# An adaLN transformer block on 8 cores: a new order of the first loads and of the modulation products

## The chip, the cores and the metric

The kernel runs on all 8 NeuronCores of one Trainium2 chip. Each core takes 2 of the 16 batch elements and holds all weights; the cores don't talk to each other. The metric is the device time of the slowest core in microseconds: 392.28 us is the median of three runs of the kernel before (391.99 to 392.55).

## The reference, cut to what matters

For each batch element there are 1024 tokens of 256 channels, 16 heads of 16 channels, and a hidden width of 704.

```python
mod = (silu(c) @ w_mod).reshape(B, 6, 1, 256)            # six rows of 256 for each batch element
sa, ca, ga, sb, cb, gb = mod[:, 0], ..., mod[:, 5]
ga = (2 * (ga >= 0) - 1) * maximum(abs(ga), 0.25)        # gb in the same way
h = layernorm(x) * (1 + ca) + sa
x = x + ga * (causal_attention(h @ w_attn + b_attn) @ w_proj + b_proj)
h = layernorm(x) * (1 + cb) + sb
x = x + gb * fp4_linear(silu(fp4_linear(h, w_gate)) * fp4_linear(h, w_up), w_down)
```

`fp4_linear` rounds both operands to a 4-bit grid, in blocks of 16 with a scale each, ahead of the product. Attention is float32, its softmax is causal over 1024 keys.

## The kernel before, in words

**Stages.** One core works on 2 elements of 1024 tokens. A half of an element is 512 tokens. For each half `front` (lines 237 to 270) loads x, takes the layernorm statistics on VectorE (`ln1_stats`), the power on GpSimd, the normalised x on ScalarE (`ln1`), transposes on TensorE (`h_T`), scale and shift by the modulation's columns (line 1238), a split of the result in two float32r parts, and the products q, k (`qk`) and v (`v`). SyncE's DMAs copy the parts of q and k into the stacked places `qst` and `kst` (`stack`). `attention` then runs over 4 groups of 4 heads and blocks of 128 keys: `scores` on TensorE, the exponential on ScalarE (line 1279), the causal mask on GpSimd (line 1093), `values` on TensorE into the one bank `psY`. `pair` and `tile` are the second half of the block: projection, second layernorm, FP4 rounding, gate, up, down.

**Order.** Each engine's order is written by hand: the table `ORDER` (lines 56 to 80) has a string for each engine, and a letter names a stage (lines 36 to 54); the units of a stage come in the order in which `add` made them. `Order.run` only looks that no stage stands ahead of what it needs. An engine runs its string in order, and what waits blocks all behind it. Letters at the start of TensorE's string: T is `h_T`, q `qk`, m `mod_rows`, j `w_proj`, V `v`, o `rows_T`, s `scores`, v `values`.

**PSUM.** TensorE's products into `psW` take three banks in turn (lines 671 to 709); a product waits until the last reader of its bank is through. `psS` is for scores and `psY` for values. At the start, both also hold small setup results (lines 600 to 605): the transposed condition, the modulation's first two rows as columns, the other four (`ps_late`), a transposed table (`ps_row_mods`) and the projection's bias.

**The setup around the change.** SyncE issues c, x, w_mod's first 512 columns, b_attn, b_proj, w_attn, w_mod's other 1024 columns, w_proj, the second half of x, then w_gate and w_up (`late_loads`); all go to one queue. w_mod lies in `prob`, the memory of the exponentials, so the first exponential (line 1276) waits for `mod_rows`, the 16 products of lines 1701 to 1706. The first scores and the first values wait for `ROWS_OPS` (lines 1790 and 1807), which VectorE's `rows_T` gives: TensorE's `mod_rows`, `w_proj`, VectorE's `mod_rows`, TensorE's `rows_T` and VectorE's copy lie ahead of it. GpSimd clears memory (lines 1057 to 1061) ahead of its first stage; line 1057 zeroes pads of `raw_ffn`, line 1060 half of `kst`, line 1061 `qst`. A float32 product is two instructions in the profile, which is why 16 products show as 32.

## Time and profile before

| What | Value |
|---|---|
| median of 3 runs | 392.28 us |
| the profiled execution, its own time | 391.59 us |
| its span on the slowest core (core 2) | 389.7 us |
| spans of the 8 cores | 385.3 to 389.7 us |
| TensorE (PE) busy | 338.6 us, 87% |
| VectorE (DVE) busy | 278.2 us, 71% |
| ScalarE (ACT) busy | 252.4 us, 65% |
| GpSimd (POOL) busy | 205.9 us, 53% |

Busy shares are means over stages with different limits. The first 37 us are a chain of single steps with TensorE idle or on small products. From 40 to 120 us the exponentials keep ScalarE busy for most of the time, and from 120 us on TensorE is busy nearly throughout. The last 50 us are the second half's chain of rounding, transposes and products. A row of the timeline merges neighbouring instructions of one form; its second number is their time together. PEld is the load of weights into TensorE, which overlaps PE. SPq rows are DMA issues: their length is the issue alone, and "to landing" is counted from the issue's start.

### The profile page before, as it was taken

The numbers are of one execution on the slowest core, as the hardware profiler recorded it, in microseconds if no ns is written. First come the engines' busy times: TensorE is split into PE (matmuls) and PEld (weight loads), VectorE is DVE, ScalarE is ACT, GpSimd is POOL, SyncE is SP. The second block draws the span as 40 slices with busy tenths as digits, with TensorE's granted clock in tenths as the row PEclk, the third lists the DMA queues.
The fourth block names the chain that finished last, engine by engine and source line by source line (L and its number), as shares of the span: only waits on it lengthen the run. The fifth ranks groups of instructions, "written<-read, shape, count | busy, mean of one in ns | idle before, by whom it ended". The sixth has DMA issues, their size and how long they took to land. (4 is left out here: it accounts for less than half of the span.)

```text
span 389.7 us, 7802 instructions; the slowest of 8 cores (385.3 to 389.7 us)
## 1 busy us (share of the span) xinstructions
PE 338.6 (87%) x2591; PEld 228.4 (59%) x2591; DVE 278.2 (71%) x542; ACT 252.4 (65%) x390; POOL 205.9 (53%) x323
## 2 busy tenths in 40 slices
PE   0589879899989999999999999899999889757982
PEld 0578434445535465667557767566776657656851
DVE  5532478578676884835979958897998598887860
ACT  1614978999979998956867787655847665222320
POOL 8601355604054628664995686686584466461620
PEclk9996989999999999999999999999999999986997
DMA  7938463524445013435324420001011001100001
GB/s 187 303 82 180 92 152 76 109 61 87 138 111 176 1 23 75 82 67 137 72 45 98 114 61 12 5 27 37 9 32 46 2 9 35 31 0 27 3 0 63
DMA packets 27573, 27.95 MB, mean 72 GB/s; under 512 B 8678, under 2 KB 19588, under 8 KB 27524
## 3 DMA queue, kind: packets, MB, share of 16 engines
q1 hardware_dynamic: 27524, 27.36, 28.5%
q8 instruction: 23, 0.38, 0.4%
q14 instruction: 26, 0.21, 0.2%
HBM read 10.30 MB, written 2.11 MB: 32 GB/s over the span
## 5 line engine op out<-in xcount | busy, mean ns | idle before, releaser
L1279 ACT ACTIVATE prob<-psS 128x1024 f32<-128x1024 f32 (+2 forms) x160 | 146.2, 941 | 32.7 <-PE psS L1795 19.6
L1093 POOL TENSOR_SCALAR_AFFINE_SELECT prob<-prob 128x128 f32<-128x128 f32 (+1 forms) x176 | 66.9, 407 | 66.0 <-ACT prob L1279 65.5
L1752 PE MATMUL psW<-wgu,xqT 128*128 128x352 f32 x384 | 76.7, 347 | 9.8 <-DVE tanh_g L1569 6.2
L1815 PE MATMUL psY<-prob,v_ones 128*17 128x256 f32 (+1 forms) x960 | 80.2, 429 | 5.3 <-POOL prob L1093 5.0
L1752 PEld LDWEIGHTS psW<-wgu,xqT 128*128 128x128 f32 x384 | 64.7, 199 | 18.6 <-issue 10.1
L1795 PE MATMUL psS<-qst,kst 64*128 64x256 f32 (+1 forms) x480 | 64.3, 355 | 2.3 <-ACT prob L1279 1.8
L1795 PEld LDWEIGHTS psS<-qst,kst 64*128 64x128 f32 x480 | 36.3, 185 | 43.2 <-issue 24.5
L1815 PEld LDWEIGHTS psY<-prob,v_ones 128*17 128x17 f32 x960 | 18.5, 96 | 37.2 <-POOL prob L1093 14.1
L844 DVE SCALAR_TENSOR_TENSOR arena<-arena,by_blocks 128x704 f32<-128x704 f32 (+1 forms) x30 | 31.6, 1053 | 1.0
L1752 PE MATMUL psW<-hT,wqkv 128*128 128x512 f32 x96 | 28.6, 439 | 2.8 <-DVE hT L1478 2.8
L1150 POOL TENSOR_TENSOR arena<-arena,h_scales 128x64 f32<-128x64 f32 (+1 forms) x30 | 26.6, 886 | 2.4
L1752 PE MATMUL psW<-wdown,hqT 128*128 128x256 f32 x204 | 27.1, 285 | 0.0
L854 DVE SCALAR_TENSOR_TENSOR arena<-step,arena 128x704 f32<-128x704 bf16 (+1 forms) x22 | 20.3, 921 | 9.1 <-ACT step L849 9.0
L1752 PEld LDWEIGHTS psW<-wdown,hqT 128*128 128x128 f32 x204 | 25.3, 191 | 1.9 <-issue 1.2
L1148 POOL TENSOR_TENSOR arena<-arena,h_step 128x704 f32<-128x704 f32 x15 | 23.3, 1550 | 5.3 <-DVE arena L854 4.6
L839 DVE TENSOR_REDUCE by_blocks<-arena 128x44 f32<-128x704 f32 (+1 forms) x30 | 23.6, 787 | 1.6
L1752 PEld LDWEIGHTS psW<-hT,wqkv 128*128 128x128 f32 x96 | 18.5, 205 | 10.5 <-issue 6.7
L1313 ACT ACTIVATE tanh_g<-psW 128x352 f32<-128x352 f32 x32 | 14.8, 463 | 13.7 <-PE psW L1752 13.7
L833 POOL TENSOR_TENSOR x_res<-x_res,dn_gated 128x256 f32<-128x256 f32 x15 | 12.1, 808 | 21.4 <-DVE dn_gated L1610 21.4
L1569 DVE SCALAR_TENSOR_TENSOR tanh_g<-tanh_g,psW 128x352 f32<-128x352 f32 x32 | 16.5, 517 | 9.7 <-ACT tanh_g L1313 9.3
L1137 POOL TENSOR_SCALAR h_step<-step 128x704 bf16<-128x704 bf16 x15 | 13.6, 909 | 16.7 <-ACT step L849 15.9
L849 ACT ACTIVATE step<-arena 128x704 bf16<-128x704 f32 (+1 forms) x22 | 16.4, 747 | 8.2 <-DVE arena L844 8.1
(150 smaller groups left out, 513.1 us busy)
## 6 DMA issues: line engine op xcount, KB each, us to landing
kst<-parts_k SPq DMA_DIRECT2D x48, 128.0 KB, 2.4
qst<-parts_q SPq DMA_DIRECT2D x48, 128.0 KB, 2.5
x_norm<-x SPq DMA_DIRECT2D x4, 512.0 KB, 5.3
x_res<-x SPq DMA_DIRECT2D x8, 256.0 KB, 3.0
out<-x_res SPq DMA_DIRECT2D x8, 256.0 KB, 2.1
y_all<-y_raw SPq DMA_DIRECT2D x48, 32.0 KB
prob<-w_mod SPq DMA_DIRECT2D x1, 1024.0 KB, 11.0
rows<-mod_dram SPq DMA_DIRECT2D x4, 256.0 KB, 5.1
```

Of the source, the lines that this page charges most:

```text
L839: chain.add(nc.vector.tensor_reduce(amax, by_block(values), AX_X, ALU.max, apply_absolute_value=True)).done()
L844: chain.add(nc.vector.scalar_tensor_tensor(out=by_block(values), in0=by_block(values), scalar=1.0 / BELOW, in1=over_block(inv), op0=ALU.mu ...
L849: return nc.scalar.activation(dst, values, ACT.Abs, scale=TO_STEP)
L854: chain.add(nc.vector.scalar_tensor_tensor(out=values, in0=sizes, scalar=TO_STEP, in1=values, op0=ALU.max, op1=ALU.add))
L1093: ins = nc.gpsimd.affine_select(out=tile, in_=tile, compare_op=ALU.is_ge, fill=0.0, base=0, pattern=[[0, places], [1, P]], channel_multipl ...
L1148: done.add(nc.gpsimd.tensor_tensor(values, values, h_step[:, :], ALU.subtract)).done()
L1150: done.add(nc.gpsimd.tensor_tensor(by_block(dst), by_block(src), over_block(scale), ALU.mult))
L1279: nc.scalar.activation(weights(n, sg, g, kb, r), score_banks(n, sg, g, kb, r), ACT.Exp, scale=D ** -0.5).then_inc(exped, 1)
L1569: nc.vector.scalar_tensor_tensor(out=silu, in0=silu, scalar=1.0, in1=bank(n, "gate", t, s)[:, 0:GUW], op0=ALU.add, op1=ALU.mult).then_inc( ...
L1752: last = nc.tensor.matmul(out_ap, *((a, w) if weight_moves else (w, a)), start=(i == 0), stop=(i == len(todo) - 1))
L1795: last = nc.tensor.matmul(score_banks(n, sg, g, kb, r)[:, t, i * w:(i + 1) * w], kst[rows_of, g, m, kb * P:(kb + 1) * P], qst[rows_of, g, ...
L1815: last = nc.tensor.matmul(psY[j * M:j * M + D + 1, off:off + w], v_ones[:, kb, g * GH + j, :], weights(n, sg, g, kb, r)[:, t, i * w:(i + 1 ...
```

## The change

- The two bias loads are issued ahead of x. `load_x` for the first half issues only x and w_mod's first 512 columns. A new SyncE stage `load_attn` waits until x has landed, then issues w_attn, w_mod's other 1024 columns and w_proj. ScalarE's string begins with `ln1`, and `split_attn` (the high part of w_attn) comes behind it.
- w_mod's 1024 columns (`raw_rows`) lie in `y_all`, the memory of attention's output, and no longer in `prob`. The moves into `y_all` wait for `mod_rows` in turn.
- `mod_rows`, `w_proj` and `rows_T` write to working banks of `psW`, so they take their turn among the three.
- The first scores wait for the bias alone, the first values for the memset of `psY`, which moves from VectorE's `mod_rows` to its `mod_cols`. The first exponential waits for the first two columns' products and the bias.
- The factor 0.5 of silu is no longer an instruction of its own (line 1357), but part of the copy of line 1359.
- GpSimd's memset of `qst` and the two of the pads move into `late_consts`, behind the first `ln1_stats`.
- All five strings of the table are new.

TensorE's order from the first `qk` on, before. `L1752` with `hT,wqkv` is `qk`, with `wqkv,hT` it is `v`; L1705 is `mod_rows`, L1715 `w_proj`, L1721 `rows_T`, L1795 `scores`, L1815 `values`.

```order
L1752 MATMUL psW<-hT,wqkv 128x512 x12
L1705 MATMUL psS<-cond_T,prob 128x2 x16
L1715 MATMUL psS<-bias_cols,wproj 128x1 x4
L1752 MATMUL psW<-wqkv,hT 128x256 x24
L1721 MATMUL psS<-ident,row_cols 20x128
L1795 MATMUL psS<-qst,kst 128x512 x4
L1752 MATMUL psW<-hT,wqkv 128x512 x6
L1795 MATMUL psS<-qst,kst 128x384 x4
L1815 MATMUL psY<-prob,v_ones 17x512 x4
```

The same place now (L1765 is `qk` and `v`, L1808 `scores`, L1717 `mod_rows`, L1727 `w_proj`, L1828 `values`):

```order
L1765 MATMUL psW<-hT,wqkv 128x512 x12
L1765 MATMUL psW<-wqkv,hT 128x256 x24
L1808 MATMUL psS<-qst,kst 128x512 x4
L1717 MATMUL psW<-cond_T,y_all 128x2 x16
L1727 MATMUL psW<-bias_cols,wproj 128x1 x4
L1808 MATMUL psS<-qst,kst 128x384 x4
L1765 MATMUL psW<-hT,wqkv 128x512 x6
L1808 MATMUL psS<-qst,kst 128x256 x4
L1808 MATMUL psS<-qst,kst 128x128 x4
L1828 MATMUL psY<-prob,v_ones 17x512 x4
L1828 MATMUL psY<-prob,v_ones 17x384 x4
L1765 MATMUL psW<-hT,wqkv 128x512 x6
```

`v` moved ahead of `mod_rows` and `w_proj`, and the first scores stand between them. `rows_T` has left this place: it now comes behind the second half's first transposes, which follow the last row shown.

SyncE's order from its first DMA on, before:

```order
L891 DMA prob<-c 2x256
L900 DMA x_norm<-x 128x4x256
L905 DMA prob<-w_mod 128x2x512
L906 DMA prob<-b_attn 6x128
L907 DMA prob<-b_proj 2x128
L908 DMA x_res<-w_attn 128x2x768
L909 DMA prob<-w_mod 128x2x1024
L911 DMA wproj<-w_proj 128x2x256
L900 DMA x_norm<-x 128x4x256
L916 DMA arena<-w_gate 128x5x256
L918 DMA arena<-w_gate 64x256
L916 DMA arena<-w_up 128x5x256
```

And now:

```order
L895 DMA prob<-c 2x256
L896 DMA prob<-b_attn 6x128
L897 DMA prob<-b_proj 2x128
L906 DMA x_norm<-x 128x4x256
L910 DMA prob<-w_mod 128x2x512
L915 DMA x_res<-w_attn 128x2x768
L916 DMA y_all<-w_mod 128x2x1024
L918 DMA wproj<-w_proj 128x2x256
L906 DMA x_norm<-x 128x4x256
L986 DMA kst<-parts_k 32x2x512 x3
L986 DMA qst<-parts_q 32x2x512 x3
L923 DMA arena<-w_gate 128x5x256
```

The biases moved ahead of x. The first two stack groups moved ahead of the loads of w_gate and w_up (L916 and L918 before, L923 and L925 now), and the wait for x stands ahead of w_attn (L915).

The diff, with lines around it left out; of the table one line of TensorE and one of SyncE stand for the five strings:

```diff
@@ -50,33 +50,33 @@
-        "w": "load_down", "S": "store_rows"},
+        "O": "load_attn", "w": "load_down", "S": "store_rows"},
...
-        "TTqqmrjVVossqssvsqsvrTvTvssVssvssvrsvsvqssvwssqvrvswssvVssvvswrvswssvqssvvssqsvssvTswTsvswsvrswv"
+        "TTqqVrVssmjssqssvvqTTrosvsvsVssvsvrssvqvsswvssqvvrsswvssVsvvsrvswswvssvsqssvsqsvsvwssTTsvvwswvrs"
...
-        "ooLssssrwsrsrosysrysesyrsseSsyrsseasoyselsrelsnlsyeysrrssdesyressrtlsysyrressysenyasryeertlyryre"
+        "oOossrLsssossrysrywserSnsryessysrssseoedsaylrslssysselreysrsyesestsrlyresyeryrssyeyrrtenslaysrye"
...
@@ -227,16 +227,17 @@
+    add('sp', 0, 'load_attn', (), [('sp', 0, 'load_x', 0)])
...
-    add('act', 0, 'split_attn', (), [('sp', 0, 'load_x', 0)])
+    add('act', 0, 'split_attn', (), [('sp', 0, 'load_attn')])
...
-            add('sp', b, 'load_x', (hf,), know(('act', b - 1, 'v_spread', NG - 1, hf)))
+            add('sp', b, 'load_x', (hf,), know(('act', b - 1, 'v_spread', NG - 1, hf), ('sp', 0, 'load_attn')))
...
@@ -299,10 +300,11 @@
-        add('pe', 0, 'mod_rows', (), [('dve', 0, 'mod_cols'), ('pe', 0, 'qk', 0, 0, 0), ('sp', 0, 'load_x', 1)])
+        add('pe', 0, 'mod_rows', (), [('dve', 0, 'mod_cols'), ('pe', 0, 'qk', 0, 0, 0), ('sp', 0, 'load_x', 1)],
+            bank_until=('dve', 0, 'mod_rows'))
...
-        add('pe', 0, 'rows_T', (), [('dve', 0, 'mod_rows')])
+        add('pe', 0, 'rows_T', (), [('dve', 0, 'mod_rows')], bank_until=('dve', 0, 'rows_T'))
...
@@ -334,9 +336,9 @@
-                    area = [exp_units[number - 2]] if number >= 2 else [('dve', 0, 'rows_T')]
+                    area = [exp_units[number - 2]] if number >= 2 else [('dve', 0, 'mod_cols')]
...
-                    ring = [('pe',) + step_key(s - PR_RING)] if s >= PR_RING else [('pe', 0, 'mod_rows')]
+                    ring = [('pe',) + step_key(s - PR_RING)] if s >= PR_RING else [('dve', 0, 'mod_cols')]
...
@@ -344,12 +346,12 @@
-                    'late_consts')] + (know(last_out[-1]) if kb == 0 and last_out else []))
+                    'late_consts'), ('dve', 0, 'mod_cols')] + (know(last_out[-1]) if kb == 0 and last_out else []))
...
-            add('sp', b, 'y_out', (g, sg), [('act', b, 'y_out', g, sg), ('pool', 0, 'late_consts')] + know(*(('pe',
-                b - 1, 'proj', p) for p in range((q + many) // (2 * P)))))
+            add('sp', b, 'y_out', (g, sg), [('act', b, 'y_out', g, sg), ('pool', 0, 'late_consts'), ('pe', 0,
+                'mod_rows')] + know(*(('pe', b - 1, 'proj', p) for p in range((q + many) // (2 * P)))))
...
@@ -588,7 +590,8 @@
-        raw_mod = prob_flat[:, 0:CC * MODS * C].rearrange("p (k n) -> p k n", k=CC)
+        raw_cols = prob_flat[:, 0:CC * 2 * C].rearrange("p (k n) -> p k n", k=CC)
+        raw_rows = y_all[:, :, 0:(MODS - 2) * C]
...
@@ -599,9 +602,6 @@
-        ps_late = psS[:, 0, 0:(MODS - 2) * CC * B].rearrange("p (k c b) -> p k c b", k=MODS - 2, c=CC)
-        ps_row_mods = psS[0:B * ROWS * CC, 1, 0:P]
-        ps_bias = psS[:, 2, 0:CC]
...
@@ -754,6 +754,10 @@
+        ps_late = bank(0, "mod_rows")[:, 0:(MODS - 2) * CC * B].rearrange("p (k c b) -> p k c b", k=MODS - 2, c=CC)
+        ps_bias = bank(0, "mod_rows")[:, HALF - CC:HALF]
+        ps_row_mods = bank(0, "rows_T")[0:B * ROWS * CC, 0:P]
...
@@ -901,12 +907,13 @@
-                sp.dma_start(raw_mod[:, :, 0:2 * C], mod[:, :, 0:2 * C]).then_inc(loaded["mod_cols"], 16)
-                sp.dma_start(bias_rows[0:3 * CC, 0, :], b_attn.rearrange("(k p) -> k p", p=P)).then_inc(loaded["biases"], 16)
-                sp.dma_start(bias_rows[3 * CC:4 * CC, 0, :], b_proj.rearrange("(k p) -> k p", p=P)).then_inc(loaded["biases"], 16)
+                sp.dma_start(raw_cols, w_mod[:, 0:2 * C].rearrange("(k p) n -> p k n", p=P)).then_inc(loaded["mod_cols"], 16)
...
+            def load_attn(n):
...
+                sp.wait_ge(x_loaded[0], 16)
...
-                sp.dma_start(raw_mod[:, :, 2 * C:MODS * C], mod[:, :, 2 * C:MODS * C]).then_inc(
+                sp.dma_start(raw_rows, w_mod[:, 2 * C:MODS * C].rearrange("(k p) n -> p k n", p=P)).then_inc(
...
@@ -992,6 +999,7 @@
+                    wait_bank(sp, written, 0, ("mod_rows",))
...
@@ -1052,15 +1060,11 @@
-            cleared = Chain(pool, pads_cleared, 0)
-            for i in range(2):
-                cleared.add(nc.gpsimd.memset(raw_ffn[half_rows:P, (i * FFC + FFC - 1) * C:(i + 1) * FFC * C], 0.0)).done()
...
-            places.add(nc.gpsimd.memset(qst[:, :, :, :].bitcast(F32), 0.0)).done()
...
+                places.add(nc.gpsimd.memset(qst[:, :, :, :].bitcast(F32), 0.0)).done()
...
@@ -1069,6 +1073,9 @@
+                cleared = Chain(pool, pads_cleared, 0)
+                for i in range(2):
+                    cleared.add(nc.gpsimd.memset(raw_ffn[half_rows:P, (i * FFC + FFC - 1) * C:(i + 1) * FFC * C], 0.0)).done()
...
@@ -1273,7 +1280,8 @@
-                    act.wait_ge(cond_multiplied, 3)
+                    act.wait_ge(cond_multiplied, 2)
+                    act.wait_ge(bias_multiplied, 1)
...
@@ -1353,10 +1361,9 @@
-                                                    op0=ALU.add, op1=ALU.mult)).done()
-            made.add(nc.vector.tensor_scalar(cond_silu, cond_silu, 0.5, None, ALU.mult))
+                                                    op0=ALU.add, op1=ALU.mult))
...
-            made.add(nc.vector.tensor_copy(cond_T[:, :, :].rearrange("p c b -> p (c b)"), ps_cond))
+            made.add(nc.vector.tensor_scalar(cond_T[:, :, :].rearrange("p c b -> p (c b)"), ps_cond, 0.5, None, ALU.mult))
...
@@ -1369,6 +1376,8 @@
+                dve.wait_ge(cols_made, 2)
+                nc.vector.memset(psY[:, :], 0.0).then_inc(cols_made, 1)
...
@@ -1387,6 +1396,7 @@
+                wait_bank(dve, written, 0, ("mod_rows",))
...
@@ -1398,17 +1408,18 @@
-                dve.wait_ge(cond_multiplied, 4)
...
+                dve.sem_inc(bank_read(0, "mod_rows"), 1)
...
-                made.add(nc.vector.memset(psY[:, :], 0.0))
...
-                dve.wait_ge(cond_multiplied, 5)
+                wait_bank(dve, written, 0, ("rows_T",))
...
+                dve.wait_ge(rows_made, ROWS_OPS)
+                dve.sem_inc(bank_read(0, "rows_T"), 1)
...
@@ -1686,25 +1697,26 @@
-            pe.wait_ge(cond_made, 3)
+            pe.wait_ge(cond_made, 2)
...
-                        last = nc.tensor.matmul(ps_cols[:, k, cc, :], raw_mod[:, ck, first:first + P],
+                        last = nc.tensor.matmul(ps_cols[:, k, cc, :], raw_cols[:, ck, first:first + P],
...
+                wait_bank(pe, read, 0, free=("mod_rows",))
...
-                        first = (2 + k) * C + cc * P
+                        first = k * C + cc * P
...
-                            last = nc.tensor.matmul(ps_late[:, k, cc, :], raw_mod[:, ck, first:first + P],
+                            last = nc.tensor.matmul(ps_late[:, k, cc, :], raw_rows[:, ck, first:first + P],
...
-                last.then_inc(cond_multiplied, 1)
+                last.then_inc(bank_written(0, "mod_rows"), 1)
...
@@ -1718,8 +1730,9 @@
+                wait_bank(pe, read, 0, free=("rows_T",))
...
-                                    ).then_inc(cond_multiplied, 1)
+                                    ).then_inc(bank_written(0, "rows_T"), 1)
...
@@ -1787,7 +1800,7 @@
-                    pe.wait_ge(rows_made, ROWS_OPS)
+                    pe.wait_ge(bias_made, 2)
...
@@ -1804,7 +1817,7 @@
-                    pe.wait_ge(rows_made, ROWS_OPS)
+                    pe.wait_ge(cols_made, 3)
```

## Rows read from the trace of the kernel before

**Rows 1.** The timeline of core 2, 0 to 21 us: start us, us, engine, line, operation.

```profile
1.23 0.41 SPq L900 DMA_DIRECT2D x_norm<-x  x1
...
2.47 3.52 POOL L1060 MEMSET kst<- 128x4096 f32 x1
...
3.20 2.92 DVE L1357 TENSOR_SCALAR prob<-prob 2x256 f32<-2x256 f32 x1
...
5.98 6.17 SPq L918 DMA_DIRECT2D arena<-w_gate  x1
...
7.76 1.90 DVE L1362 COPY prob<-prob 8x128 f32<-8x128 f32 x1 [0.94 <-DMA prob<-b_proj]
...
10.01 3.57 PE L1695 MATMUL psY<-cond_T,prob 128*128 128x2 f32 x16
...
10.21 1.40 DVE L1465 BATCH_NORM_STATS2 stats<-x_norm 128x6 f32<-128x256 f32 x4
...
10.89 0.67 ACT L1186 ACTIVATE wqkv<-x_res 128x512 fp32r<-128x512 f32 x1 [8.17 <-DMA x_res<-w_attn]
...
13.90 2.07 ACT L1230 ACTIVATE x_norm<-x_norm,offset,rstd 128x256 f32<-128x256 f32 x4 [1.21 <-POOL offset L1082]
...
17.18 0.78 ACT L1238 ACTIVATE h_full<-psW,mod_cols 128x512 f32<-128x512 f32 x1 [1.21 <-PE psW L1742]
...
20.82 5.46 PE L1752 MATMUL psW<-hT,wqkv 128*128 128x512 f32 x12 [2.82 <-DVE hT L1478]
```

**Rows 2.** DMA issues of core 2, 1.2 to 3.2 us: KB each, us to landing.

```profile
x_norm<-x SPq DMA_DIRECT2D x1, 512.0 KB, 3.9
...
prob<-w_mod SPq DMA_DIRECT2D x1, 512.0 KB, 6.0
...
x_res<-w_attn SPq DMA_DIRECT2D x1, 768.0 KB, 7.9
```

**Rows 3.** The page, DMA issues: KB each, median us to landing.

```profile
qst<-parts_q SPq DMA_DIRECT2D x48, 128.0 KB, 2.5
```

**Rows 4.** The timeline of core 2, 26 to 53 us.

```profile
26.08 3.85 PE L1705 MATMUL psS<-cond_T,prob 128*128 128x2 f32 x32
...
27.82 1.81 SPq L979 DMA_DIRECT2D qst<-parts_q  x3
...
29.79 1.71 PE L1715 MATMUL psS<-bias_cols,wproj 128*128 128x1 f32 x8
...
31.37 5.47 PE L1752 MATMUL psW<-wqkv,hT 128*128 128x256 f32 x24
...
36.63 0.34 PE L1721 MATMUL psS<-ident,row_cols 128*20 128x128 f32 x1
...
37.44 0.73 PE L1795 MATMUL psS<-qst,kst 64*128 64x512 f32 x4 [0.46 <-DVE dn_gated L1411]
...
38.10 1.67 PE L1752 MATMUL psW<-hT,wqkv 128*128 128x512 f32 x6
...
49.49 2.12 PE L1752 MATMUL psW<-wqkv,hT 128*128 128x256 f32 x12 [1.61 <-issue]
...
52.33 1.51 ACT L1279 ACTIVATE prob<-psS 128x768 f32<-128x768 f32 x2 [0.83 <-PE psS L1795]
```

**Rows 5.** Stretches of core 2: us, busy time by engine, PEclk, DMA share, GB/s.

```profile
30.00:36.00 6.00, 6.00 (x30) 6.00 (x30) 1.83 (x11) 1.69 (x4) 1.21 (x2) 0.50 0.82 168
...
37.00:48.00 11.00, 9.98 (x72) 5.09 (x72) 4.16 (x8) 10.08 (x16) 3.69 (x12) 1.00 0.47 112
```

**Rows 6.** The timeline of core 1, ScalarE, 58 and 324 us.

```profile
58.63 0.61 ACT L1286 ACTIVATE y_raw<-psY 128x512 f32<-128x512 f32 x1
...
324.30 0.39 ACT L1286 ACTIVATE y_raw<-psY 128x256 f32<-128x256 f32 x1 [0.21 <-PE psY L1815]
```

**Rows 7.** The same line on core 2, 59 and 326 us.

```profile
59.59 0.60 ACT L1286 ACTIVATE y_raw<-psY 128x512 f32<-128x512 f32 x1
...
326.19 0.38 ACT L1286 ACTIVATE y_raw<-psY 128x256 f32<-128x256 f32 x1 [0.21 <-PE psY L1815]
```

45 lines of the change are left out of this document (23 added, 22 removed).

## The prediction, on record before the changed kernel was run

> **What bounds the kernel now.** I read the spans of the cores first, then the timeline from the start, the DMA issues with their landings, the waits by engine, and the stretches with the granted clock; last the same instruction on two cores. The chain of waits ends at 389.7 us and goes back through work that the change only renumbers, so the question is how early attention starts and whether that lasts.
>
> The start is a chain. x is issued at 1.23 us and lands 3.9 us later, at 5.1 [rows 1, 2], but its statistics (line 1465) begin at 10.21 [rows 1]. In between stands VectorE. A 2x256 multiply takes 2.92 us (line 1357) and ends just behind the memset of `kst` (2.47 + 3.52 = 5.99); the copy of the biases takes 1.90 us and ends at 9.66 [rows 1]. From the statistics it is 3.69 us to `ln1` at 13.90, the first scale and shift stands at 17.18, the first `qk` at 20.82 [rows 1]. The stack group of q is issued at 27.82. Its third DMA goes out some 1.2 us later and takes 2.5, so it has landed at 31.5 [rows 3, 4]. The first scores come only at 37.44: `mod_rows` (26.08), `w_proj` (29.79), `v` (31.37) and `rows_T` (36.63) stand ahead of them [rows 4]. TensorE's granted clock is at half, 1.2 GHz, from 30 to 36 us, where it ran `w_proj` and `v` behind the small products [rows 5].
>
> Does a delay here last? Two cores tell. Core 1 writes `y_raw` (line 1286) at 58.63 us and core 2 at 59.59, 0.96 later; near the end they stand at 324.30 and 326.19, 1.89 apart [rows 6, 7]. So what is lost or won by 60 us is not given back, and I count it in full.
>
> **The change part by part.**
>
> *Up to the statistics.* x stands behind two bias issues of about 0.4 us each, so it goes out at 2.05 and lands at 5.95 by the 3.9 [rows 1, 2]. The multiply of line 1357 is gone. The two pad memsets no longer precede `kst`, which should end some 0.7 us earlier, at 5.3 (an estimate: GpSimd has them between its first constants and 2.47). The bias copy ends there, and 0.55 us later, as from 9.66 to 10.21 [rows 1], VectorE is free at 5.9. I take 6.5, since 8 cores load at once: 3.7 us earlier.
>
> The waits of VectorE are told by the Trainium skill (SBUF — State Buffer, Who interferes with whom): a copy or `tensor_scalar` in a two-port mode and a GpSimd instruction hold a shared port pair one at a time. By that rule the 2.92 us are wait and not work, and the trace agrees (6.12 against the memset's 5.99). With the 1.90 us of the bias copy as work of its own, from the biases' landing on, it would end near 5.6 instead of 5.4 and the sum would be 0.2 worse; by the rule it is as above.
>
> *Up to the first qk.* 6.5 + 3.69 gives `ln1` at 10.2, done at 12.3 (2.07). ScalarE's split of w_attn comes behind it: two pieces of 0.67 and two of half the size, 2.1 in all [rows 1], to 14.4. w_attn is issued at 6.1. The queue ahead of it holds w_mod's columns, which land 6.0 after an issue at 2.5, thus 8.5; w_attn's own part of the queue was 3.2 us (10.8 less 7.7, with the 7.9 and the 6.0 counted from issues some 1.7 and 0.45 us behind x's [rows 1, 2]), so it lands at 11.7, hidden under `ln1`. The products of line 1695 start at 8.5 and take 3.57, to 12.1, hidden too. The scale and shift at 14.4 stands for 17.18, and `qk` at 18.0 for 20.82: 2.8 us earlier. Part of the 3.7 is lost to the split, which was hidden ahead of `ln1`.
>
> *Up to the first scores.* The q stack follows 7.0 us behind `qk`, at 25.0, and has landed at 28.7 [rows 3, 4]. `v` lies ahead: from 23.5 it takes 5.47 as before or 4.2 (twice the 2.12 of twelve products [rows 4]), to 27.7 or 29.0; it costs 0 to 0.3. Scores start at 28.7 for 37.44: **8.7 us earlier**. What queues behind ScalarE's wait for them is the copies of `v`, the second `ln1` and the spreads, done before the next scores come.
>
> *What comes in between now.* `mod_rows`, `w_proj` and `rows_T` are not removed; they stand behind the first scores. `w_proj` is 1.71 and `rows_T` 0.34 [rows 4]. `mod_rows` took 3.85 for 32 instructions, 0.12 each, at full clock; the same form at the start (line 1695) took 3.57 for 16, 0.22 each [rows 1, 4], which is 7.1 for 32. Ahead of it TensorE had done 5.46 us of `qk` with no pause, and the clock stood at half only from 30 us on, when `mod_rows` was over [rows 1, 4, 5]. Now it comes behind a pause of about 1 us and 0.7 us of scores, so the clock may fall in the middle of it. I take 6.0 of 3.85 to 7.1: **8.0 us back**, 5.9 to 9.2.
>
> *The low clock moves too.* Before, it lay on `v`, and the `qk` of 38.10 ran at 1.67 for six; at the start six took half of 5.46 [rows 1, 4]. Now that `qk`, two scores and perhaps the first values follow `w_proj`: 1.1 for the `qk` and 0.4 for the rest: **1.5 back**, 0 to 2.5.
>
> *Waits that go.* From 37 to 48 us TensorE is idle for 1.0 of 11.0 us [rows 5], for exponentials that are now done early. The exponential at 52.33 waited 0.83 for scores that stood behind twelve products of `v` (49.49, 2.12) [rows 4]; those products now come behind. I count 1.0 and 1.1: **2.1 gained**, 0 to 3.
>
> *Free.* `late_loads` go out behind two stack groups, and the next two groups behind them. `y_all` is first written behind the first `y_raw` copy, long after its w_mod rows have been read. The memset of `qst` (now from 10) is waited for by the stack at 22. `load_down` goes later and is read far later. The memset of `psY` (0.5) sits on VectorE while ScalarE splits. The rest of the table I count at nothing, bounds 1 us either way: the order of scores against gate and up is the same to within one or two stages.
>
> **The sum.** −8.7 + 8.0 + 1.5 − 2.1 = −1.3. On the profiled execution's 391.59 us (389.7 of span and 1.9 around it) that is 390.3; that execution lies 0.7 under the median, so on the scale of the runs it is 392.3 − 1.3 = **391.0**. The ends, all bounds one way (with 0.8 either way on the start), would be −7.6 and +5.1; not all go one way, and the likeliest case's own range is 388.8 to 392.8.
>
> **The rivals.**
>
> *The full gain.* If the clock stays at 2.4 GHz through `mod_rows`, that term is 5.9, the low clock's is near 0 and the sum is −8.7 + 5.9 − 2.1 = −4.9, thus 387.4 us. For it: core 2 held that clock through `mod_rows` before [rows 4]. Against it: the pause ahead.
>
> *w_attn comes late.* The Trainium skill (DMA: Bandwidth & Descriptors, Rules for kernel authors) says to issue a DMA early and wait for it late; the change does the reverse. In this kernel: with 7.9 us from issue to landing as before [rows 2], w_attn lands at 14.0, the split ends at 16.1, and 1.7 us are lost: 392.7, no change. Against it: the 7.9 was mostly queue, which is shorter now.
>
> *The setup products slow attention's start: slower.* Place: TensorE from 29 to 45 us. `mod_rows` takes 7.1, the low clock stays over the first `qk`, both values and the transposes (2.5), and the waits that go are replaced by ScalarE's wait for the second scores, which come near 38.3: −8.7 + 9.2 + 2.5 − 1.0 = +2.0, thus 394.3 us. It decides from the point where scores of the second key block start later than about 37. For it: one small product at the start cost 0.22. Against it: ScalarE has 4 us of other work ready.
>
> *The loads of w_gate and w_up block the stack.* SyncE once sat 6.17 us in an issue (5.98) with the queue full [rows 1]. Behind a second such stall the k stack of the next group would go out near 36 and land near 39, ahead of its first reader after 40. This is hidden, or costs under 1.
>
> **How the numbers follow.** Forecast case 0.42, full gain 0.22, w_attn late or the blocked stack 0.14, slower 0.22. A difference under 0.2% (0.8 us) is what a measurement here can't tell from none. The forecast case lies at 391.0 with its range to both sides: 0.30 faster, 0.09 the same, 0.03 slower. Full gain gives 0.22 faster; the late load 0.03 faster, 0.08 the same, 0.03 slower; the slow case 0.02 the same and 0.20 slower. Together 0.55 faster, 0.19 the same, 0.26 slower. The range goes from 387.2, which leaves out the far half of the full gain, to 394.2, which leaves out half of the slow case.
>
> **What would show it.** Statistics of x near 6.5 and `qk` near 18.0; a split that waits for ScalarE and not for w_attn; the first scores near 28.7; `mod_rows` at 0.12 or at 0.22 each and the granted clock beside it; TensorE's second scores near 37; the second group's `y_raw` copy against 59.59. The forecast is wrong if the first scores come after 30, if the gap between first and second scores is not near 8.5 us, or if the lead at 60 us is not the lead at the end.

## The result: slower, where no change or a small gain was forecast

The changed kernel took 397.72 us (median of 15 runs, 393.97 to 402.62), the kernel before 391.70 us (median of 15, 391.10 to 392.62). The ratio is 1.0131 with a 95% interval from 1.0103 to 1.0159, so about 5 us more. The medians hold all runs; the ratios, here and below, leave out those more than 1.5% above the same kernel's fastest or with one half of the chip slow (two of 15 here, five of 12 each in e3 and e4, whose ratios are therefore low if anything). The prediction was 391.0 us (387.2 to 394.2): wrong in sign and outside its range.

The spans of the changed kernel's cores (us from the first to the last instruction, mean granted TensorE clock) already say that one core is no longer like the next. Before, they lay between 385.3 and 389.7 us.

```profile
core 0: 385.1 us, clock 0.968
...
core 2: 396.3 us, clock 0.942
...
core 5: 396.8 us, clock 0.949
```

The best core is as good as the best before, the worst is 7 us worse. Which one is worst changes from run to run (cores 2 to 7 all were). Over the compared runs the mean of all spans is 391.0 us; before's is 388.5 (its runs beside e1 below). And the slowest core stands 4.2 us above the mean of its run, against 2.4 before. So there are two questions: what costs each core 2.5 us, and what drives them apart.

**The front.** The timeline of the changed kernel, core 5, the slowest, 0 to 50 us (it answers to [rows 1, 4]):

```profile
1.74 3.51 POOL L1064 MEMSET kst<- 128x4096 f32 x1
1.93 0.40 SPq L906 DMA_DIRECT2D x_norm<-x  x1
...
3.75 1.58 DVE L1369 COPY prob<-prob 8x128 f32<-8x128 f32 x1
...
8.09 0.37 SPq L915 DMA_DIRECT2D x_res<-w_attn  x1
8.09 1.41 DVE L1476 BATCH_NORM_STATS2 stats<-x_norm 128x6 f32<-128x256 f32 x4 [2.12 <-DMA x_norm<-x]
...
11.79 2.07 ACT L1237 ACTIVATE x_norm<-x_norm,offset,rstd 128x256 f32<-128x256 f32 x4 [9.09 <-POOL offset L1089]
...
14.80 0.68 ACT L1193 ACTIVATE wqkv<-x_res 128x512 fp32r<-128x512 f32 x1 [0.94 <-DMA x_res<-w_attn]
...
20.21 5.41 PE L1765 MATMUL psW<-hT,wqkv 128*128 128x512 f32 x12 [4.32 <-DVE hT L1489]
25.45 2.98 PE L1765 MATMUL psW<-wqkv,hT 128*128 128x256 f32 x24
30.89 0.73 PE L1808 MATMUL psS<-qst,kst 64*128 64x512 f32 x4 [2.46 <-DMA qst<-parts_q]
31.55 6.37 PE L1717 MATMUL psW<-cond_T,y_all 128*128 128x2 f32 x32
37.79 1.84 PE L1727 MATMUL psW<-bias_cols,wproj 128*128 128x1 f32 x8
39.56 1.01 PE L1808 MATMUL psS<-qst,kst 64*128 64x384 f32 x4
40.50 2.93 PE L1765 MATMUL psW<-hT,wqkv 128*128 128x512 f32 x6
```

The bias copy ends at 5.33, but VectorE then waits 2.12 us for x. On core 0 the same statistics do not wait:

```profile
5.89 1.39 DVE L1476 BATCH_NORM_STATS2 stats<-x_norm 128x6 f32<-128x256 f32 x4
```

The first q, k products come at 20.21 on core 5 and at 16.89 on core 0, where before they came between 20.82 and 20.84 on all eight. v then runs at the full clock (2.98 us, where it took 5.47 [rows 4]), TensorE waits 2.46 us for q's stack, and nearly everything from `mod_rows` to the q, k products of 40.50 (2.93 us for six, where six took 1.67 [rows 4]) runs at half clock.

**The first late wait.** SyncE's issues and TensorE's waits on core 5:

```profile
66.85 0.49 SPq L930 DMA_DIRECT2D x_res<-w_down  x1
...
69.94 0.51 SPq L935 DMA_DIRECT2D mod_dram<-dn_gated  x1
73.41 0.37 SPq L942 DMA_DIRECT2D rows<-mod_dram  x1
73.89 3.30 SPq L986 DMA_DIRECT2D qst<-parts_q  x3
...
76.67 0.63 PE L1828 MATMUL psY<-prob,v_ones 128*17 128x256 f32 x8 [1.20 <-POOL prob L1100]
79.07 0.50 PE L1808 MATMUL psS<-qst,kst 64*128 64x512 f32 x2 [1.77 <-DMA qst<-parts_q]
```

`store_rows` issues the store at 69.94 and waits for it to land (2.96 us, 70.45 to 73.41). q's stack for the second half's scores stands behind it. The stretches of core 5 (us, busy time of each engine with its instructions, PEclk, DMA share, GB/s) show what follows:

```profile
76.00:78.00 2.00, 0.63 (x8) 0.13 (x8) 1.77 (x4) 2.00 (x5) 0.61 (x2) 1.00 0.55 135
78.00:80.00 2.00, 0.93 (x7) 0.52 (x7) 0.14 (x1) 0.35 (x2) 0.76 (x2) 1.00 0.40 89
80.00:82.00 2.00, 2.00 (x14) 0.89 (x13) 0.00 (x0) 1.72 (x2) 0.00 (x0) 0.51 0.17 37
...
84.00:86.00 2.00, 2.00 (x11) 0.51 (x4) 1.56 (x3) 1.85 (x4) 0.00 (x0) 0.50 0.95 202
...
222.00:224.00 2.00, 1.19 (x6) 1.18 (x6) 0.83 (x3) 2.00 (x3) 0.73 (x1) 0.85 0.00 0
224.00:226.00 2.00, 2.00 (x18) 0.92 (x20) 1.15 (x3) 0.77 (x2) 0.00 (x0) 0.50 0.04 4
```

TensorE is busy for 1.56 of 4 us, and then the granted clock is 0.50, 1.2 GHz, until about 87. The wait is paid twice. The other cores show the same and where it stops: all eight wait 1.20 to 1.22 us for the mask, and then 1.25 to 2.84 us for the stack on the six cores whose clock fell, but only 0.79 and 0.85 us on cores 3 and 7, where it stayed at 1.00. In the kernel before the clock was 1.00 on all eight cores from 60 to 210 us; its core 5:

```profile
60.00:210.00 150.00, 143.76 (x1060) 80.79 (x1059) 106.86 (x208) 127.99 (x196) 79.42 (x157) 1.00 0.37 86
76.00:80.00 4.00, 3.73 (x27) 2.11 (x25) 2.46 (x5) 3.79 (x6) 0.26 (x1) 1.00 0.57 119
```

**The second late wait** shows in the two rows from 222 us on of the changed kernel's stretches. On core 5, near 221 us:

```profile
221.94 0.63 ACT L853 ACTIVATE x_step<-arena 128x512 bf16<-128x512 f32 x1 [3.51 <-DVE arena L848]
...
222.81 1.60 PE L1765 MATMUL psW<-wgu,xqT 128*128 128x352 f32 x6 [1.89 <-DVE tanh_g L1580]
```

ScalarE stood 3.51 us for VectorE's `x_quant`, with exponentials queued behind, and TensorE 1.89 us for a bank that a gate's read frees. The eight cores all wait alike (1.88 to 1.91 us); on six of them the clock then fell, on cores 0 and 1 it did not.

### The profile page after: what moved, and what is told of

Read it like the earlier page. It is cut to its first block and busy times, and to the rows that moved or that the text cites. A ratio compares the mean times of both kernels' runs of the same rounds, so it can differ in the third digit from the quotient of the medians.

```text
span 396.8 us, 7806 instructions; the slowest of 8 cores (385.1 to 396.8 us)
## 1 busy us (share of the span) xinstructions
PE 342.6 (86%) x2591; PEld 231.4 (58%) x2591; DVE 270.3 (68%) x541; ACT 252.2 (64%) x390; POOL 205.5 (52%) x323
## 5 line engine op out<-in xcount | busy, mean ns | idle before, releaser
L1100 POOL TENSOR_SCALAR_AFFINE_SELECT prob<-prob 128x128 f32<-128x128 f32 (+1 forms) x176 | 65.7, 401 | 72.2 <-ACT prob L1287 71.6
L1765 PE MATMUL psW<-wgu,xqT 128*128 128x352 f32 x384 | 76.1, 345 | 11.0 <-DVE tanh_g L1580 8.2
L1828 PE MATMUL psY<-prob,v_ones 128*17 128x256 f32 (+1 forms) x960 | 81.4, 438 | 4.7 <-POOL prob L1100 3.4
L1765 PEld LDWEIGHTS psW<-wgu,xqT 128*128 128x128 f32 x384 | 64.1, 197 | 20.1 <-issue 13.6
L1808 PE MATMUL psS<-qst,kst 64*128 64x256 f32 (+1 forms) x480 | 64.4, 362 | 6.4 <-DMA qst<-parts_q 4.2
L1808 PEld LDWEIGHTS psS<-qst,kst 64*128 64x128 f32 x480 | 36.8, 191 | 47.3 <-issue 23.2
L1828 PEld LDWEIGHTS psY<-prob,v_ones 128*17 128x17 f32 x960 | 19.2, 97 | 37.8 <-issue 13.9
L1765 PE MATMUL psW<-hT,wqkv 128*128 128x512 f32 x96 | 30.3, 460 | 4.3 <-DVE hT L1489 4.3
L1157 POOL TENSOR_TENSOR arena<-arena,h_scales 128x64 f32<-128x64 f32 (+1 forms) x30 | 29.2, 974 | 2.4
L1765 PE MATMUL psW<-wdown,hqT 128*128 128x256 f32 x204 | 26.9, 284 | 3.0 <-DVE arena L1591 2.3
L1765 PEld LDWEIGHTS psW<-wdown,hqT 128*128 128x128 f32 x204 | 24.9, 188 | 5.3 <-issue 4.6
L1765 PEld LDWEIGHTS psW<-hT,wqkv 128*128 128x128 f32 x96 | 19.6, 218 | 12.2 <-issue 8.3
L1591 DVE TENSOR_TENSOR arena<-tanh_g,psW 128x352 f32<-128x352 f32 x32 | 16.4, 512 | 10.7 <-PE psW L1765 9.9
```

The lines of the kernel that those rows point to most:

```text
L1100: ins = nc.gpsimd.affine_select(out=tile, in_=tile, compare_op=ALU.is_ge, fill=0.0, base=0, pattern=[[0, places], [1, P]], channel_multipl ...
L1157: done.add(nc.gpsimd.tensor_tensor(by_block(dst), by_block(src), over_block(scale), ALU.mult))
L1591: nc.vector.tensor_tensor(hid[:, t % 2, GU_FIRST[s]:GU_FIRST[s] + GUW], tanh_g[:, k % 2, :], bank(n, "up", t, s)[:, 0:GUW], ALU.mult).then ...
L1765: last = nc.tensor.matmul(out_ap, *((a, w) if weight_moves else (w, a)), start=(i == 0), stop=(i == len(todo) - 1))
L1808: last = nc.tensor.matmul(score_banks(n, sg, g, kb, r)[:, t, i * w:(i + 1) * w], kst[rows_of, g, m, kb * P:(kb + 1) * P], qst[rows_of, g, ...
L1828: last = nc.tensor.matmul(psY[j * M:j * M + D + 1, off:off + w], v_ones[:, kb, g * GH + j, :], weights(n, sg, g, kb, r)[:, t, i * w:(i + 1 ...
```

## One table of marks

All experiments are read at the same marks: means over the 8 cores of each kernel's profiled execution (us; the two last lines are of all compared runs). `y_raw` is ScalarE's copy of a finished piece of attention's output out of `psY`, so the first one tells when attention has got going. e1 to k3 are explained below.

| mark | before | after | e1 | k1 | e2 | g1 | h1 | k3 |
|---|---|---|---|---|---|---|---|---|
| statistics of x | 10.21 | 6.95 | 6.87 | 6.95 | 6.95 | 6.93 | 6.72 | 6.90 |
| first q, k products | 20.83 | 18.29 | 21.11 | 18.20 | 18.47 | 18.51 | 17.84 | 18.00 |
| first scores | 37.16 | 28.86 | 36.70 | 33.99 | 29.02 | 29.10 | 33.72 | 28.45 |
| `mod_rows`, its length | 4.15 | 6.50 | 4.13 | 4.22 | 6.48 | 6.53 | 4.09 | 6.77 |
| second scores | 39.42 | 37.77 | 39.23 | 36.47 | 37.86 | 37.99 | 36.09 | 42.44 |
| first `y_raw` | 50.8 | 52.2 | 51.5 | 48.7 | 52.6 | 52.4 | 47.9 | 53.6 |
| its range over the cores | 0.5 | 4.8 | 5.2 | 4.1 | 4.0 | 4.5 | 4.1 | 3.4 |
| second `y_raw` | 59.1 | 59.6 | 59.9 | 56.7 | 60.6 | 60.0 | 56.4 | 61.7 |
| last `y_raw` | 325.0 | 329.3 | 325.4 | 322.6 | 327.2 | 324.8 | 320.4 | 325.6 |
| mean span, against before's | 0 | +2.5 | 0.0 | −3.1 | −0.4 | −3.3 | −5.5 | −1.1 |
| time, ratio to before | 1 | 1.0131 | 1.0010 | 0.9924 | 1.0016 | 0.9943 | 0.9877 | 0.9998 |

## The experiments

Each kernel was timed against the kernel before on the same chip, in five rounds. Those of one paragraph group shared their runs of before. All times of before lay between 391.7 and 393.6 us, so ratios are compared, not times.

**e1: the code without the order.** All code edits, the five strings of before:

```diff
-        "oOossrLsssossrysrywserSn...        (SyncE, and the other four strings)
+        "oOoLssssrwsrsrosysrysesyrsse...    (before's, with load_attn put in)
```

> All code edits of the change, with the order table of the kernel before (only load_attn is put in, ahead of the second load_x). It separates the code from the new order. Theory A (the order costs the time: in the trace of the changed kernel TensorE stands still for about 3 us near 77 us and for about 2 us near 221 us, and the granted clock is 0.50 for some 6 and 4 us behind each): here both places are as before, so the time is 390 to 393 us, the cores' spans lie within 5 us of each other, and the clock is 1.00 from 60 to 330 us. Rival B (the code costs it: w_attn waits for x, mod_rows in working banks at the low clock): 395 us or more, and spans as far apart as in the changed kernel (385 to 397 us). The stage itself would tell too: under A the products of q, k start within 1 us of 20.8 us and what is lost before 60 us is under 1 us.

Measured: 393.08 us, ratio 1.0010 (0.9994 to 1.0025). The clock stayed at 1.00 from 60 to 210 us. So the code alone costs nothing net, and the order costs the 1.3%. The front was not as expected, though: q, k start at 19.5 us on four cores and 22.2 to 23.1 on the others. e1's ScalarE, core 1:

```profile
14.52 0.67 ACT L1193 ACTIVATE wqkv<-x_res 128x512 fp32r<-128x512 f32 x1 [11.72 <-DMA x_res<-w_attn]
...
16.23 2.07 ACT L1237 ACTIVATE x_norm<-x_norm,offset,rstd 128x256 f32<-128x256 f32 x4
```

With the split first, `ln1` stands behind the late w_attn, and the early statistics are lost.

**e2: `store_rows` later.** In SyncE's string of the changed kernel (S is `store_rows`; `load_norms`, n, an issue of 0.4 us that reads what was stored, goes along):

```diff
-        "oOossrLsssossrysrywserSnsryessysrsss
+        "oOossrLsssossrysrywsersryessSnysrsss
```

> The changed kernel; in SyncE's order alone store_rows and load_norms go from ahead of q's first stack of the second half to behind the stacks of its second group. SyncE waits for the store to land (3 us in the changed kernel, 70.5 to 73.4 us on core 5), and q's stack was issued only behind it, so the scores waited until 79.07. Theory A: that wait goes; the gap of TensorE near 77 us shrinks from about 3 us in all to about 1.2 us (what is left waits for GpSimd's mask), the clock stays at 1.00 from 60 to 100 us on most cores, and the time falls by 2 to 4 us to 394 to 396 us. Rival C (TensorE waits there for the masks or for ScalarE anyway and the half clock comes all the same): the gap is as long, the time stays within 1 us of 397.7.

Measured: 394.23 us, ratio 1.0016 (0.9987 to 1.0044), the mean of the spans 2.8 us below the changed kernel's. On core 7, SyncE and TensorE:

```profile
68.72 1.79 SPq L986 DMA_DIRECT2D qst<-parts_q  x3
...
74.69 0.63 PE L1828 MATMUL psY<-prob,v_ones 128*17 128x256 f32 x8 [1.22 <-POOL prob L1100]
...
79.72 0.59 SPq L935 DMA_DIRECT2D mod_dram<-dn_gated  x1
81.85 0.39 SPq L942 DMA_DIRECT2D rows<-mod_dram  x1
```

```profile
76.00:78.00 2.00, 2.00 (x20) 0.92 (x17) 0.16 (x1) 2.00 (x4) 0.77 (x2) 1.00 0.45 91
```

The wait for the mask stays (1.22 us), the wait for the stack is gone, and the clock is 1.00 from 60 to 105 us on all eight cores. SyncE's wait for the store is still there (80.31 to 81.85), and no wait of TensorE follows it.

**e3 and e4: VectorE's gate first.** e3 alone, e4 with e2's edit:

```diff
-        "...QhogunlrxdgyurhyhsXd...   (x: x_quant (3), d: down (2), g: gate (4, 1))
+        "...QhogunlrdgxyurhyhsXd...
```

> The changed kernel; in VectorE's order alone the reads of down (2) and gate (4, 1) go ahead of x_quant (3), 2 us of work. In the changed kernel TensorE waited 1.9 us at 220.9 to 222.8 us of core 5 for the bank that this gate's read frees, and ran at half clock from 224 to 227 us behind it. Theory A: the wait shrinks to under 1 us, the clock stays at 1.00 from 210 to 240 us, the time falls by 1 to 2.5 us, to 395.5 to 396.5 us. Rival C (another wait takes its place, since VectorE has the same work): the low spell stays on at least half of the cores and the time is within 1 us of 397.7.

> The edits of the two kernels before it together. Theory A: both gaps and their low spells go, the spans of the cores lie within 6 us of each other and the time is 391.5 to 394 us; what stays above the kernel before is the front (first y_raw 1 to 4 us later than before, mod_rows at the low clock). Rival B (the front is the whole loss): 396 us or more.

Measured: e3 397.62 us, ratio 1.0079 (1.0048 to 1.0111); e4 395.93 us, ratio 1.0053 (1.0023 to 1.0083), no better than e2. The low spell between 210 and 240 us stayed on six cores in both: theory A missed here. Both traces are of executions that took longer than most (398.99 and 396.40 us), but what they show is the same on every core: the wait at this place is 2.20 or 2.21 us on all eight of both. e4, core 3, ScalarE and TensorE:

```profile
216.24 0.63 ACT L853 ACTIVATE x_step<-arena 128x512 bf16<-128x512 f32 x1 [4.23 <-DVE arena L848]
...
217.83 0.80 PE L1808 MATMUL psS<-qst,kst 64*128 64x256 f32 x4 [2.20 <-ACT prob L1287]
```

VectorE now does `x_quant` later, ScalarE's `x_abs` waits for it longer (4.23 us), and the exponentials queued behind `x_abs` are what TensorE waits for. One wait had taken the place of the other.

**g1: the exponentials ahead of `x_abs` too.** e4, and in ScalarE's string:

```diff
-        "...lgsgryssxsshsshv...
+        "...lgsgryssssxhsshv...
```

> The kernel e4 (store_rows moved back, VectorE's reads of down and gate ahead of x_quant) with one more move: in ScalarE's order x_abs (3) goes behind the exponentials of the scores (3, 0, 2) and (3, 0, 3). In e4 ScalarE stood behind x_abs, which waits for x_quant, TensorE waited 2.2 us for those exponentials, and the clock fell all the same. Theory A: now TensorE has no wait over 1 us at 210 to 224 us, the clock is 1.00 from 210 to 240 us on at least 6 cores, and the mean of the cores' spans falls by 1 to 2 us against e2's 388.2; the time 391.5 to 393.5 us. Rival C: the wait moves on once more, the low spell stays at 0.94 or below on most cores, the time is that of e4, 394 to 396 us.

Measured: 391.51 us, ratio 0.9943 (0.9911 to 0.9976): below the kernel before. g1's core 4, the slowest, in the stretch that had the wait:

```profile
214.00:216.00 2.00, 2.00 (x20) 1.48 (x22) 1.90 (x6) 1.39 (x3) 0.26 (x1) 1.00 0.00 0
216.00:218.00 2.00, 1.91 (x22) 1.18 (x15) 1.06 (x3) 2.00 (x4) 0.07 (x1) 1.00 0.04 4
```

TensorE has no wait left there, and the clock is 1.00 from 210 to 240 us on all eight cores. The second wait was worth 2.9 us of the mean span (from −0.4 to −3.3, each against its own runs of before), where 1 to 2 were expected. VectorE's move alone bought nothing (e4); ScalarE's alone was not tried.

**f1: `store_rows` early in the kernel before.** The opposite test:

```diff
-        "ooLssssrwsrsrosysrysesyrsseSsyrsse...
+        "ooLssssrwsrsrosysryseSsyrssesyrsse...
```

> The kernel before, with one letter of SyncE's order moved: store_rows, with its wait for the store to land, goes ahead of q's first stack of the second half (stack 0, 0, 1), where the changed kernel has it. It puts the suspected cost alone into the kernel before. Theory A: SyncE stands for some 2 to 3 us there, q's stack and what is queued behind it come that much later, TensorE waits longer between 66 and 75 us, and where the granted clock falls, there is a spell of 0.50 behind it: 392.5 to 395 us, the mean over the cores' spans up by 1 to 3 us. Rival D (in the changed kernel the late stack only hurt because its whole order was tight there): within 0.2% of the kernel before.

Measured: 393.34 us, ratio 0.9984 (0.9960 to 1.0007): rival D. SyncE on core 4:

```profile
66.10 0.50 SPq L928 DMA_DIRECT2D mod_dram<-dn_gated  x1
67.67 1.82 SPq L979 DMA_DIRECT2D qst<-parts_q  x3
```

The store landed within 1.07 us there, not 2.96, and q's stack was issued at 67.67, 6 us earlier than on the changed kernel's core 5. In the changed kernel w_down's load (66.85) was issued 3 us ahead of the store; that it made the store slow is likely but was not tried. A store at the same place costs nothing in one order and 2.8 us in the other.

**f2 and f4: the front's first suspects, on e2.** f2 puts `mod_rows` and `w_proj` ahead of v on TensorE alone; f4 drops `load_attn`'s wait for x.

```diff
-        "TTqqVrVssmjssqss...          (f2)
+        "TTqqmjVrVssssqss...
-                sp.wait_ge(x_loaded[0], 16)   (f4, in load_attn)
```

> The changed kernel with store_rows moved back (as e2), and in TensorE's order mod_rows and w_proj back ahead of the products of v, where the kernel before has them. Theory A2 (the tiny products behind the first scores start after a wait of 2.5 us, so they, w_proj, the second scores and the q, k products of the second half run at clock 0.50): here the 32 products take about 3.9 us in place of 6.4, the second key block's scores start 3 to 5 us earlier (from 39.6 on core 5 to about 35 to 37), and the time falls by 1 to 3 us against e2's 394.2, to 391.5 to 393; the cores' spans lie closer. Rival E (v's products take over the low clock, 5.5 us in place of 3, and the q stack is late anyway): within 1 us of e2, 393.2 to 395.2.

> The changed kernel with store_rows moved back (as e2), without load_attn's wait for x: w_attn, w_mod's rows and w_proj are issued at once, behind w_mod's first columns. It tells what the wait for x does. Theory F (w_attn's late landing is paid for by the earlier x): x lands at 4 to 7 us and the first products of q, k start within 0.5 us of e2's, the time is within 1 us of e2's 394.2. Rival G (the wait costs): q, k start 1 us or more earlier, the time is 1 to 2 us less. Rival H (it gains): x lands later, q, k 1 us or more later, and the time 1 to 2 us more.

Measured: f2 396.15 us, ratio 1.0038 (1.0009 to 1.0067), by the ratios 0.9 us above e2, so rival E and not theory A2; f4 394.82 us, ratio 1.0017 (0.9988 to 1.0047), the same as e2, with q, k at 18.27 for 18.47: theory F. In f2 `mod_rows` took 4.2 us and the second scores came at 35.8 in the mean, but the first `y_raw` at 53.8. TensorE, core 0:

```profile
40.86 0.69 PE L1808 MATMUL psS<-qst,kst 64*128 64x384 f32 x2 [3.40 <-ACT prob L1287]
```

ScalarE's string still had the copies of v and the second `ln1` ahead of the exponentials, so f2 was no clean test of the place of `mod_rows`. In h1 and k2 the strings of ScalarE and VectorE go along.

**h1: before's front, the rest as g1.** The first 36 letters of TensorE, 34 of ScalarE and 22 of each other engine are before's, except ScalarE's first two:

```diff
-        "TTqqVrVssmjssqssvvqTTrosvsvsVssvsvrs...   (TensorE)
+        "TTqqmrjVVossqssvsqsvrTvTvssVssvssvrs...
-        "npTTqqrsVnVsvvvssqvssqTTrsbssysVssb...     (ScalarE)
+        "npTTqqrVnVvssqsvssvqvsrTTbssysssVsb...
```

> The kernel g1 (three local moves in the changed order) with the stretch up to about 60 us in the order of the kernel before on every engine (first 36 letters of TensorE, 34 of ScalarE, 22 each of VectorE, GpSimd and SyncE; late_loads ahead of the stacks, mod_rows and w_proj ahead of v), only ScalarE's first two letters as in the changed kernel (ln1 ahead of the split of w_attn). It tells what the new front brings. In the changed kernel the first products of q, k start 2.5 us earlier than before in the mean of the cores, yet the first y_raw comes 1.4 us later. Theory I (mod_rows behind the first scores at half clock eats the gain): the first y_raw comes at 48.5 to 50.5 us in the mean of the cores, where g1 has 52.4, the mean of the spans falls by 1 to 3.5 us against g1's 386.0, the time is 388 to 391 us. Rival J (the front's order is worth nothing, a later wait takes it): within 1 us of g1, 390.5 to 392.5.

Measured: 388.06 us (median of 6), ratio 0.9877 (0.9853 to 0.9901): theory I, a little beyond its forecast (first `y_raw` at 47.9 us), and 1.2% faster than the kernel before. h1's core 1:

```profile
23.99 4.42 PE L1717 MATMUL psW<-cond_T,y_all 128*128 128x2 f32 x32
...
34.65 0.73 PE L1808 MATMUL psS<-qst,kst 64*128 64x512 f32 x4
35.31 1.67 PE L1765 MATMUL psW<-hT,wqkv 128*128 128x512 f32 x6
```

The first scores wait for nothing and come 5 us later than in the changed kernel, but `mod_rows` is short, the q, k products behind run at the full clock (1.67), and the first `y_raw` comes 4.5 us earlier than in g1.

**h2 and h3: the loads.** On g1, `late_loads` back ahead of the stacks (h2), and w_mod's first columns issued behind the wait for x (h3):

```diff
-        "oOossrLssso...   (h2)
+        "oOoLssrssso...
+                sp.dma_start(raw_cols, ...)   (h3: from load_x to load_attn, behind the wait)
```

> The kernel g1 with late_loads (four DMA issues of w_gate and w_up, 2.6 us of SyncE's queue) back ahead of the first stacks. In the changed kernel they are issued between the first q stack and the stacks of the second group, and TensorE waits 2.5 us for that first stack. Theory K (the loads' packets beside the stack's make it land late, and the stacks of the second group wait behind the issues): the first scores start 0.5 to 2 us earlier, the time is 0.5 to 2 us below g1's. Rival L (the big loads, issued early, slow w_attn and w_mod's rows instead): q, k start later, the time is 0 to 2 us above g1's.

> The kernel g1 with the load of w_mod's first columns issued behind the wait for x too, so that x has nothing beside it but c and the biases. In the changed kernel x lands 3.6 us after its issue on one core of each pair (0, 1), (2, 3), (4, 5), (6, 7) and about 6 us on the other. Theory M (both cores of a pair draw on one supply, so the second x waits for the first core's x and columns): the late cores' statistics start at about 7 us in place of 7.5 to 8.7, the cores' spans lie closer, and the time falls by up to 1 us. Rival N (the columns then come late, mod_cols holds up the scale of h_T, w_attn lands later still): the first products of q, k start 0.5 to 2 us later on all cores and the time rises by as much.

Measured: h2 390.74 us, ratio 0.9957 (0.9932 to 0.9982), with the first scores 0.47 us earlier: neither theory, the loads hardly matter. h3 391.47 us, ratio 0.9970 (0.9948 to 0.9991): the late cores' statistics moved to 6.1 to 6.6 us as theory M had it, but q, k came 1.0 us later in the mean (19.5), as rival N had it.

**k1, k2 and k3: what h1 is made of.** k1 is e1 with `ln1` ahead of the split; k2 is h1 with SyncE's and GpSimd's first letters as in the changed kernel; k3 is h1 with the setup products behind the first scores:

```diff
-        "pnTTqqrVnVvss...   (k1, ScalarE, against e1)
+        "npTTqqrVnVvss...
-        "TTqqmrjVVossqs...  (k3, TensorE, against h1)
+        "TTqqrVVssmjoqs...
```

> The kernel e1 (all code edits, the order of before on every engine) with ScalarE's first two letters exchanged: ln1 ahead of the split of w_attn. In e1 the split stood first, waited for the late w_attn, and the first products of q, k started at 21.1 us in the mean of the cores, later than before's 20.8. Theory P (the code's early statistics are a real gain once ln1 does not stand behind w_attn): q, k at 17.8 us, first y_raw at 48 us, and the mean of the spans 2 to 3 us below before's, the time 389 to 391 us. Rival Q (h1's gain is mostly the later order): the mean of the spans within 1 us of before's, 391.5 to 393 us.

> The kernel h1 with SyncE's and GpSimd's first letters as in the changed kernel (late_loads between the first q stack and the stacks of the second group), TensorE, ScalarE and VectorE as in h1. Theory I (the place of mod_rows and what ScalarE does around it decides): like h1, first y_raw at 47.5 to 49 us, time within 1 us of h1's 388.1. Rival K (SyncE's queue decides): first y_raw at 50 us or later, time 2 us or more above h1's.

> The kernel h1 with one move in TensorE's order: mod_rows, w_proj and rows_T go from ahead of v's products to behind the first two scores, as in the changed kernel; it puts the suspected cost alone into the best kernel. Theory I: TensorE waits for the first q stack ahead of them, so the 32 products take about 6.5 us in place of 4.1, w_proj, the second scores and the next q, k products follow at half clock; the first y_raw comes at 50 to 52.5 us in place of 47.9 and the time is 2 to 4 us above h1's 388.1. Rival R (their place matters little, v's products run at full clock in exchange and pay for it): the first y_raw within 1 us of 47.9, the time within 1 us of h1's.

Measured: k1 389.80 us, ratio 0.9924 (0.9898 to 0.9950): theory P, the code is worth 3 us once `ln1` goes first. k1's ScalarE, core 0:

```profile
11.85 2.07 ACT L1237 ACTIVATE x_norm<-x_norm,offset,rstd 128x256 f32<-128x256 f32 x4 [9.16 <-POOL offset L1089]
...
14.08 0.69 ACT L1193 ACTIVATE wqkv<-x_res 128x512 fp32r<-128x512 f32 x1 [0.16 <-DMA x_res<-w_attn]
```

k2: 388.70 us, ratio 0.9879 (0.9848 to 0.9910), as h1, so SyncE's queue in the front does not decide. k3: 393.18 us, ratio 0.9998 (0.9970 to 1.0026), 1.2% above h1, more than the 2 to 4 us expected. TensorE on k3's core 0:

```profile
27.26 0.73 PE L1808 MATMUL psS<-qst,kst 64*128 64x512 f32 x4 [2.48 <-DMA qst<-parts_q]
27.93 6.84 PE L1717 MATMUL psW<-cond_T,y_all 128*128 128x2 f32 x32
34.63 1.85 PE L1727 MATMUL psW<-bias_cols,wproj 128*128 128x1 f32 x8
38.21 0.39 PE L1734 MATMUL psW<-ident,row_cols 128*20 128x128 f32 x1 [1.73 <-DVE row_cols L1413]
38.31 2.90 PE L1765 MATMUL psW<-hT,wqkv 128*128 128x512 f32 x6
```

Its first `y_raw` is 5.7 us later (53.6 for 47.9). The rows name 2.7 us of longer `mod_rows`, 1.7 of a wait for VectorE that came along with `rows_T`, and 1.2 of q, k products at half clock. v was 2.2 us shorter at the full clock, and TensorE waited 2.48 us for the stack instead. The first scores came 5.3 us earlier and bought nothing. The 1.7 us are k3's own, since in the changed kernel `rows_T` comes later and waits 0.78 us; so k3 prices the three small stages together, a little too high, and not `mod_rows` alone.

## Why the prediction was wrong, step by step

- *Statistics at 6.5 us (−3.7).* Half right. 5.89 on four cores, 7.8 to 8.3 on the other four; the mean is 6.95. I had read the landing of x on core 2 alone ([rows 2], 3.9 us). On the other cores of the kernel before it took 5.8, 3.7, 6.5, 5.3, 3.6, 3.7 and 6.4 us (cores 0, 1, 3, 4, 5, 6, 7), and the bias copy hid all of it until 10.21. The change took the cover away.
- *`kst` at 5.3, the bias copy then.* Right: 5.25 and 5.33.
- *w_attn lands at 11.7, hidden under `ln1`.* Wrong by 3 us on core 5: issued at 8.09 and landed by 14.80, so the split waited 0.94. It is the rival "w_attn comes late", and the Trainium skill's rule to issue a DMA early and wait late (DMA: Bandwidth & Descriptors, Rules for kernel authors) points at it. The price in the end was small: dropping the wait changed nothing (f4), while `ln1`'s place decided (e1 against k1, 0.9%).
- *First q, k products at 18.0.* The mean is 18.29. On the slowest core it is 20.21, a gain of 0.6 and not 2.8, and the slowest core is what is timed.
- *First scores at 28.7.* 28.86 in the mean, 30.89 on core 5: the stack's landing set them, as forecast. But v ahead of them was mis-sized, at 4.2 to 5.47 us. The 4.2 was twice a row of 2.12 for twelve products that lay partly at half clock; at the full clock v took 3.08 in the mean. So the pause ahead of `mod_rows`, put at about 1 us, was 2.53.
- *`mod_rows` 6.0, `w_proj` 1.7, second scores near 37.* 6.50, 1.84 and 37.77 in the mean. The gap from the first scores to the second was 8.9 for the 8.5 forecast. At this point the sum stood at −1.65 in the mean, where I had −0.7.
- *The low clock +1.5 and the waits that go −2.1.* This is the first step whose miss turned the sum. From the second scores to the second `y_raw` I forecast 0.6 us less than before; it was 21.8 us for 19.7, 2.1 more. The products of q, k alone lost 1.26 (2.93 for 1.67), and ScalarE waited 3.00 us for the second scores, up to 40.29 on core 5, so the exponentials "done early" were only the first two. At 60 us the mean lead of 1.3 was a loss of 0.5.
- *"What is lost or won by 60 us is not given back" and "the rest of the table I count at nothing, bounds 1 us either way".* The step that gave the sign. Two waiting stages put ahead of work that TensorE needs cost the mean span 2.8 and 2.9 us (e2, g1). I had compared the order of scores with gate and up, "the same to within one or two stages", but not what each waiting stage has queued behind it: `store_rows` with its wait for its own store, `x_abs` with its wait for `x_quant`. One stage is enough there. Rival 3, "the setup products slow attention's start", named the mechanism in the front and the point of decision rightly (second scores after 37), but its 2 us are not what made 5. The rest of the new order was no nothing either way: k1 and h1 differ by 0.2 us at the second `y_raw`, by 2.1 at the last and by 2.4 in the mean span, so with the waits out the later part of the new order is the better one. And the two cores of [rows 6, 7] were thin evidence for "not given back": cores 1 and 6 of the same execution stood 0.06 us apart at the second `y_raw` (58.63 and 58.57) and 1.67 apart at the last, with core 6 the later one.
- *One core for all.* The range of the first `y_raw` over the cores went from 0.5 to 4.8 us, and in all kernels with the new code it is between 3.2 and 5.2. The low spells then added to it: by the last `y_raw` it is 9.6 us in the changed kernel, 6.1 in g1 and 4.0 in h1. The mean span explains 2.5 of the 5 us, the larger distance of the slowest core from the mean about 1.8; the remaining 0.8 or so is within the intervals.

What stays open: the size of what the front's order is worth (g1 against h1). In the two profiled executions it is 4.5 us at the first `y_raw`, 4.3 at the last and 4.5 in the mean span; over all runs the mean span differs by 3.2 us, and by 2.2 when each is taken against its own runs of before, which lay 1.0 us apart. And it is open why the later part of the new order leaves a wider spread (h1) than before's (k1) at a lower mean.
